# Edge pass of a graph layer: one of two one-hot column blocks, and one row selection, made by ScalarE instead of VectorE

## Chip, cores and metric

The kernel runs on 1 core of one Trainium2 chip. The metric is the device time of one execution in microseconds; the time of a kernel is the median of its runs.

## Reference

One graph transformer layer over 6250 nodes with 256 features and 100000 edges, sorted by destination. It has a layer norm, a graph attention (8 heads of 32), a linear attention with memory keys, and a mixture of 8 experts with the best 2. What the change touches is the graph attention:

```python
h = (x @ W.T).reshape(n, H, D)
h_src, h_dst = h[src], h[dst]
alpha = einsum(h_src, a_src) + einsum(h_dst, a_dst)
enc = relu(edge_attr @ edge_W.T + edge_b).reshape(-1, H, D)
alpha = alpha + sum(enc * h_dst, axis=-1)
alpha = where(alpha >= 0, alpha, 0.2 * alpha)
ex = exp(alpha - segment_max(alpha, dst)[dst])
attn = ex / maximum(segment_sum(ex, dst)[dst], 1e-10)
out = segment_sum(h_src * attn[..., None], dst) + bias
```

## The kernel before

`edge_pass` goes over the edges in 55 batches of 8 pairs. A pair `p` of batch `n` is 256 edges whose destinations are looked up in one tile of 128 nodes. Batches run in a loop of 12 batches a turn; the first three and the last few are written out. The engines work on three batches at once: for batch `n` (flag `new`) the edge encodings and the logits are made, for `n - 1` (`met`) the running maximum and the exponents, for `n - 2` (`old`) the weighted sums. Each batch goes through four quarters `q` of two pairs each, and each engine has its own order of work, written out by hand, with semaphores between them.

What each engine does in a quarter:

- PE (TensorE): `encode` (L850) multiplies the edge attributes of a pair into `ps_enc`; `fetch` (L863) multiplies the pair's one-hot columns (`onehot[half]`, four pairs to a half) with the tile's node rows `hd` and so fetches every edge's destination row; `collect` (L875) sums the weighted rows of batch `n - 2` by destination; in the last quarter come `turn_back` (L892, L894), in the first `meet_fades` (L901).
- ACT (ScalarE): `encoded` (L771) takes `ps_enc` through a relu into `enc`; `sources` (L784) copies the row numbers that the next gather uses; `distances` (L779) and `hot_rows` (L790) make the one-hot rows for `collect`, as relu(1 - |i - local|); in the last quarter `exponents` (L795) and `fades` (L799 to L804).
- DVE (VectorE): `weigh` (L960), `multiply` (L947, the product of `enc` and the fetched rows), `accumulate` (L970), `reduce` (L952), and the small steps of the maximum. `one_hot(n, 1)` (L938) compares `loc_row[1]`, the destinations of the second half of the batch's edges, with the row number; it stands in quarter 1 behind `weigh`. `one_hot(n + 1, 0)` closes a batch. `first_rows` (L1014) makes `row_sel`, which selects the rows that continue a tile, in quarter 3.
- POOL (GpSimd) gathers source rows (L746), with indices from `sources`.
- SP issues the other transfers in one order. In batch `n`: the four `hd` tiles of the first half (L709), each behind the `fetch` that read that buffer last (`hd_done`); then `bring_edges(n, 1)`, which brings `ea_t[1]` (L699) and `loc_row[1]` (L701, 128 rows of 2 KB, one row read for all partitions); then the masks (L716, 128 rows of 768 B); then the four tiles of the second half, and `bring_edges(n + 1, 0)`.

So `loc_row[1]` of batch `n` is issued behind `fetch(n - 1, 7)`, the last of the batch ahead. `multiply(n, p)` waits for `fetch(n, p)` and for `encoded(n, p)`; `encoded(n, p)` waits for `encode(n, p)` and for `multiply(n, p - 2)`.

Of the kernel before, what the change touches and what calls it, by code (L numbers as in the profile page):

```python
# [18 lines left out]
BF16 = mybir.dt.bfloat16  # L19
# [621 lines left out]
def edge_pass(nc, k):  # L641


    with ExitStack() as ctx:
# [22 lines left out]
        rise = sb("rise", [P, 1])  # L667
        fade = sb("fade", [P, 1])
        row_sel = sb("row_sel", [P, P])
        fade_by_h = sb("fade_by_h", [P, H])  # L670
        ps_hd = ps("ps_hd", [P, 4, 512])
        ps_enc = ps("ps_enc", [P, 2, C])
# [15 lines left out]
        shifted_ready, rise_ready, exp_ready, fade_ready, ex_turned = (  # L688
            sem("shifted_ready"), sem("rise_ready"), sem("p_exp_ready"), sem("fade_ready"), sem("ex_turned"))
        sel_ready, fade_spread, fade_met, faded = sem("sel_ready"), sem("fade_spread"), sem("fade_met"), sem("faded")  # L690
        weighted_ready, away_ready, onehot_f_ready, summed, added = (
            sem("weighted_ready"), sem("away_ready"), sem("onehot_f_ready"), sem("summed"), sem("added"))
        block = ctx.enter_context(nc.Block())
# [38 lines left out]
        @block.gpsimd  # L732
        def _(pool):
            for s in range(2):
                nc.gpsimd.memset(ea_t[s][:, :], 1.0).then_inc(set_up, 1)
            nc.gpsimd.memset(enc[:, :, :, :], 1.0).then_inc(set_up, 1)

            def gather(n, s):
                pool.wait_ge(weighted_ready, n * 4 + 1)
                pool.wait_ge(idx_ready, n + 1)  # L740
                pool.sem_inc(pool_seen, 1)
                for v in range(VB):
                    if v % 4 == 0 and v > 0:
                        pool.wait_ge(weighted_ready, n * 4 + (v // 4 + 1))
                        pool.sem_inc(pool_seen, 1)
                    pool.indirect_dma_start(rows[s][:, v, :], None, k.h_rows[:, :],  # L746
                                            bass.IndirectOffsetOnAxis(ap=src_idx[s][:, v:v + 1], axis=0)).then_inc(rows_in[s], 16)

            with pool.Fori(0, TURNS) as it:
                for j in range(LONG):  # L750
                    gather(it * LONG + j, j % 3)
            for n in range(LONG * TURNS, NBATCH):
                gather(n, n % 3)

        @block.scalar
        def _(act):
            act.sem_inc(hd_done, 4)
            act.sem_inc(enc_taken, 1)
            act.sem_inc(prod_done, 2)
            act.sem_inc(reduced, 2)  # L760
            act.sem_inc(shifted_ready, 3)
            act.sem_inc(logits_ready, 3)
            act.sem_inc(faded, 1)
            act.sem_inc(weighted_ready, 12)
            act.sem_inc(summed, 4)

            def encoded(n, p):
                w = n * PB + p
                act.wait_ge(enc_done, w + 1)
                act.wait_ge(prod_done, w + 1)  # L770
                nc.scalar.activation(enc[:, p % 2].rearrange("p v (h d) -> p v h d", d=HW)[:, :, :, 0:D],  # L771
                                     ps_enc[:, :, :].rearrange("p v (h d) -> p v h d", d=D), ACT.Relu).then_inc(enc_taken, 1)

            def distances(n, q, pair):
                for b in range(2):
                    v = 2 * pair + b
                    if b == 0 and pair == 0:
                        act.wait_ge(onehot_f_ready, n * 4 + (q + 1))
                    nc.scalar.activation(away[:, v, :], k.iota_row[:, :], ACT.Abs, scale=-1.0,  # L779
                                         bias=k.local_col[:, bass.ds(n * VB + (4 * q + v), 1)]).then_inc(away_ready, 1)  # L780

            def sources(n, s):
                act.wait_ge(logits_ready, n + 1)
                nc.scalar.copy(src_idx[s][:, :], k.src_col[:, bass.ds(n * VB, VB)]).then_inc(idx_ready, 1)  # L784

            def hot_rows(n, q):
                act.wait_ge(away_ready, n * VB + (4 * q + 4))
                act.wait_ge(summed, n * PB + (2 * q + 2))
                a = 4 * (q % 2)
                nc.scalar.activation(onehot_f[:, a:a + 4, :], away[:, :, :], ACT.Relu, scale=-1.0, bias=1.0).then_inc(onehot_f_ready, 1)  # L790

            def exponents(m):
                act.wait_ge(shifted_ready, m + 4)
                act.wait_ge(ex_turned, m + 1)
                nc.scalar.activation(ex_t[:, :], shifted[:, :], ACT.Exp).then_inc(exp_ready, 1)  # L795

            def fades(m):
                act.wait_ge(weighted_ready, m * 4 + 12)
                nc.scalar.activation(rise[:, :], ps_ends[:, 1:2], ACT.Relu, scale=-1.0, bias=best[:, 0:1]).then_inc(rise_ready, 1)  # L799
                act.wait_ge(rise_ready, m + 1)  # L800
                nc.scalar.activation(fade[:, :], rise[:, :], ACT.Exp, scale=-1.0).then_inc(fade_ready, 1)
                act.wait_ge(fade_ready, m + 1)
                act.wait_ge(fade_met, m + 1)
                nc.scalar.activation(fade_by_h[:, :], k.ident[:, 0:H], ACT.Copy, scale=fade[:, 0:1]).then_inc(fade_spread, 1)  # L804

            def batch(n, j, new, met, old, ahead):
                for q in range(4):
                    for pair in range(2):
                        if new:
                            encoded(n, 2 * q + pair)  # L810
                        if ahead and q == 0 and pair == 0:
                            sources(n + 1, (j + 1) % 3)
                        if met and q == 3 and pair == 1:
                            exponents(n - 1)
                        if old and q < 3:
                            distances(n - 2, q + 1, pair)
                        if met and q == 3:
                            distances(n - 1, 0, pair)
                    if old and q < 3:
                        hot_rows(n - 2, q + 1)  # L820
                    if met and q == 3:
                        hot_rows(n - 1, 0)
                        fades(n - 1)

            act.sem_inc(ex_turned, 1)
            act.sem_inc(fade_met, 1)
            act.sem_inc(onehot_f_ready, 1)
            for s in range(3):
                sources(s, s)
            batch(0, 0, True, False, False, False)  # L830
            batch(1, 1, True, True, False, False)
            batch(2, 2, True, True, True, True)
            with act.Fori(0, TURNS) as it:
                for j in range(LONG):
                    batch(it * LONG + (3 + j), j % 3, True, True, True, True)
            for n in range(TAIL, NBATCH):
                batch(n, n % 3, True, True, True, n < NBATCH - 1)
            batch(NBATCH, NBATCH % 3, False, True, True, False)
            batch(NBATCH + 1, (NBATCH + 1) % 3, False, False, True, False)

        @block.tensor
        def _(pe):
# [10 lines left out]
            def fetch(n, p):  # L853
                half = p // 4
                w = n * PB + p
                if p % 4 == 0:
                    pe.wait_ge(onehot_ready, n * 2 + (half + 1))
                pe.wait_ge(hd_in[p % 4], n * 32 + (16 * half + 16))
                pe.wait_ge(prod_done, w + 1)
                for v in range(2):  # L860
                    c = (p % 4) * EW + v * P
                    for i in range(3):
                        last = nc.tensor.matmul(ps_hd[:, 2 * (p % 2) + v, 0:ROW], onehot[half][:, c:c + P],  # L863
                                                hd[p % 4][:, i * ROW:(i + 1) * ROW], start=i == 0, stop=i == 2)
                last.then_inc(hd_done, 1)
# [67 lines left out]
        def _(dve):  # L933
# [75 lines left out]
                dve.wait_ge(best_step, m * 6 + 6)  # L1009
                nc.vector.tensor_tensor(shifted[:, :], ps_alpha[:, :], best[:, :], ALU.subtract).then_inc(shifted_ready, 1)  # L1010

            def first_rows(m):
                dve.wait_ge(fade_met, m + 1)
                nc.vector.tensor_scalar(row_sel[:, :], k.iota_row[:, :], k.first_at[:, bass.ds(m, 1)], None, ALU.is_equal).then_inc(sel_ready, 1)  # L1014

            def batch(n, j, turn, new, met, old, older):
                s, s1, s2 = j, (j + 2) % 3, (j + 1) % 3
                if older:
# [1 line left out]
                for q in range(4):  # L1020
                    if old and q % 2 == 0:
                        tiles = node_tiles(dve, k, n - 2, q // 2)
                    if old:
                        weigh(n - 2, q, s2)
                    if new and q == 1:
                        one_hot(n, 1)
                    for b in range(2):
                        if new:
                            multiply(n, 2 * q + b)
# [12 lines left out]
                        scans(n - 1, s1, turn if j > 0 else turn - 1)  # L1042
                    if met and q == 2:
                        across_visits(n - 1, s1)
                    if met and q == 3:
                        first_rows(n - 1)
                    if new:
                        reduce(n, q, s)
                    if new and q == 3 and not (isinstance(n, int) and n == NBATCH - 1):
# [1051 lines left out]
```

## Time and profile before

| what | value |
|---|---|
| median of 3 runs | 2666.03 us (2659.88 to 2666.28) |
| the profiled execution | 2663.1 us |
| its span, first to last instruction | 2661.4 us |
| busy over the whole span: PE, DVE, ACT, POOL | 2110.0, 1844.6, 1209.4, 1257.7 us |
| transfers of `loc_row` over the whole span | 110, of 256 KB each |
| first and last `loc_row` transfer issued at | 382.1 us, 1577.5 us |

The edge pass lies between some 380 and 1620 us of the span; stages before and behind it are not touched. Busy time is the sum over instructions with overlaps counted once. An instruction on DVE or ACT begins some tenths of a microsecond before the one ahead has ended, so the step from one start to the next is what it costs its engine, not its own duration.

### The profile page before, as it was taken

What the parts mean: (1) busy time and instruction counts of PE and PEld (TensorE: products, weight loads), DVE (VectorE), ACT (ScalarE), POOL (GpSimd) and SP (SyncE); (2) the same over time, 40 slices, a digit from 0 to 9 for tenths busy, and PEclk for the clock granted to TensorE, in tenths of its full rate; (3) what the DMA queues carried; (4) which work ended last, traced back from release to release, by engine and by line L of the source; (5) the groups of instructions that cost most, each with busy time, mean ns of one, the idle gap of its engine ahead of it and who ended that gap; (6) DMA issues with size and microseconds to landing.
All of it is one profiled execution on the core that took longest, in us unless ns stands there. A gap on an engine that the chain in (4) does not pass through costs nothing. (4 is left out here: it accounts for less than half of the span.)

```text
span 2661.4 us, 55294 instructions
## 1 busy us (share of the span) xinstructions
PE 2110.0 (79%) x12705; PEld 1687.7 (63%) x12706; DVE 1844.6 (69%) x4035; ACT 1209.4 (45%) x3132; POOL 1257.7 (47%) x1410
## 2 busy tenths in 40 slices
PE   0297757787777778777878785877999999999994
PEld 0165435555555555555555553767989888989983
DVE  3588969999899989998999998473333333333331
ACT  0065615555555555555555553543333333333331
POOL 3022027777667767776776750042334333333431
PEclk9998889999899999999999997578999999999997
DMA  6334058777677767776777764354222222222224
GB/s 161 98 140 138 3 171 249 218 215 212 189 216 211 213 191 212 218 212 193 213 217 208 215 177 124 119 163 134 34 36 36 34 34 36 34 34 36 36 34 112
DMA packets 235949, 367.77 MB, mean 138 GB/s; under 512 B 48143, under 2 KB 183835, under 8 KB 235481
## 3 DMA queue, kind: packets, MB, share of 16 engines
q0 software_dynamic: 63296, 159.73, 24.7%
q1 hardware_dynamic: 166077, 199.18, 24.4%
q10 hardware_dynamic: 6348, 6.40, 0.7%
q8 instruction: 72, 1.18, 0.2%
q14 instruction: 156, 1.28, 0.1%
HBM read 316.04 MB, written 61.97 MB: 142 GB/s over the span
## 5 line engine op out<-in xcount | busy, mean ns | idle before, releaser
L746 POOL DMA_INDIRECT rows<-h_rows,row_idx x880 | 844.3, 959 | 356.8 <-issue 245.6
L875 PE MATMUL ps_sum<-weighted,onehot_f 128*128 128x264 f32 x1760 | 465.5, 410 | 199.0 <-DVE arena L970 168.9
L771 ACT ACTIVATE enc<-ps_enc 128x512 f32<-128x512 f32 x440 | 262.6, 597 | 527.0 <-PE ps_enc L850 517.4
L875 PEld LDWEIGHTS ps_sum<-weighted,onehot_f 128*128 128x128 f32 x1760 | 310.7, 195 | 297.5 <-ACT onehot_f L790 159.8
L863 PE MATMUL ps_hd<-hd,onehot 128*128 128x264 bf16 x2640 | 376.9, 280 | 34.8 <-issue 17.2
L1874 PE MATMUL e_ps_ht<-e_rows_t,w_now 128*128 128x128 f32 x3360 | 400.0, 278 | 0.0
L1874 PEld LDWEIGHTS e_ps_ht<-e_rows_t,w_now 128*128 128x128 f32 x3360 | 385.1, 193 | 5.9 <-issue 0.2
L1836 POOL DMA_INDIRECT node_out<-e_out,node_row x105 | 181.6, 1730 | 421.8 <-ACT e_out L1918 332.3
L1884 PE MATMUL e_ps_y<-arena,hidden_t 128*128 x1680 | 380.0, 380 | 0.0
L1884 PEld LDWEIGHTS e_ps_y<-arena,hidden_t 128*128 128x128 f32 x1680 | 311.5, 190 | 38.9
L947 DVE TENSOR_TENSOR prod<-enc,ps_hd 128x528 f32<-128x528 f32 x440 | 306.5, 698 | 21.5 <-PE ps_hd L863 11.3
L863 PEld LDWEIGHTS ps_hd<-hd,onehot 128*128 128x128 bf16 x2640 | 256.9, 99 | 82.2 <-issue 36.3
L779 ACT ACTIVATE away<-iota_row,local_col 128x128 f32<-128x128 f32 x880 | 299.9, 391 | 0.2
L960 DVE TENSOR_TENSOR weighted<-rows,ps_misc 128x1056 f32<-128x1056 f32 x220 | 274.0, 1246 | 24.3 <-issue 12.1
L952 DVE TENSOR_REDUCE alpha<-prod 128x32 f32<-128x1056 f32 x220 | 274.0, 1245 | 0.1
L1980 DVE TENSOR_SCALAR hidden_t<-e_ps_ht,b_cols 128x128 f32<-128x128 f32 x420 | 118.3, 344 | 217.9 <-PE e_ps_ht L1874 217.9
L1918 ACT ACTIVATE e_out<-e_ps_y,row_weight 128x256 f32<-128x256 f32 x105 | 49.7, 473 | 401.6 <-PE e_ps_y L1884 401.6
L850 PE MATMUL ps_enc<-enc_w,ea_t 128*128 128x256 bf16 x880 | 172.1, 278 | 25.9 <-DMA ea_t<-ea_part_rows 13.5
L970 DVE TENSOR_TENSOR arena<-arena,ps_sum 128x264 f32 x440 | 185.9, 422 | 4.9 <-DVE arena L970 3.3
L1963 DVE TENSOR_SCALAR e_rows<-e_rows 128x256 f32<-128x256 f32 x106 | 43.7, 413 | 182.0 <-DMA e_rows<-x_rows,from_row_now 182.0
L1985 DVE COPY w_now<-w_t 128x1024 f32 x106 | 74.4, 702 | 132.7 <-issue 132.6
L1826 POOL DMA_INDIRECT e_rows<-x_rows,from_row_now x106 | 108.0, 1018 | 86.3 <-POOL from_row_now L1823 82.5
(358 smaller groups left out, 2693.5 us busy)
## 6 DMA issues: line engine op xcount, KB each, us to landing
hd<-hd_part_rows SPq DMA_DIRECT2D x440, 198.0 KB
loc_row<-local_rows SPq DMA_DIRECT2D x110, 256.0 KB
w_raw<-in_W SPq DMA_DIRECT2D x16, 1024.0 KB, 12.2
rows<-h_rows,row_idx POOLq DMA_INDIRECT x880
hd_part_rows<-h_parts SPq DMA_DIRECT2D x49, 198.0 KB, 2.0
h_rows<-h_row SPq DMA_DIRECT2D x49, 136.0 KB, 1.7
base_rows<-base_ring SPq DMA_DIRECT2D x49, 128.0 KB, 1.7
g_base<-base_rows SPq DMA_DIRECT2D x7, 896.0 KB
```

The source lines that it names most:

```text
L746: pool.indirect_dma_start(rows[s][:, v, :], None, k.h_rows[:, :], bass.IndirectOffsetOnAxis(ap=src_idx[s][:, v:v + 1], axis=0)).then_inc(r ...
L771: nc.scalar.activation(enc[:, p % 2].rearrange("p v (h d) -> p v h d", d=HW)[:, :, :, 0:D], ps_enc[:, :, :].rearrange("p v (h d) -> p v h ...
L779: nc.scalar.activation(away[:, v, :], k.iota_row[:, :], ACT.Abs, scale=-1.0, bias=k.local_col[:, bass.ds(n * VB + (4 * q + v), 1)]).then_i ...
L863: last = nc.tensor.matmul(ps_hd[:, 2 * (p % 2) + v, 0:ROW], onehot[half][:, c:c + P], hd[p % 4][:, i * ROW:(i + 1) * ROW], start=i == 0, s ...
L875: last = nc.tensor.matmul(ps_sum[p % 2][:, 0:ROW], onehot_f[:, b, :], weighted[:, b, :], start=v == 0, stop=v == 1)
L947: nc.vector.tensor_tensor(prod[:, b:b + 2, :], enc[:, p % 2], ps_hd[:, 2 * (p % 2):2 * (p % 2) + 2, 0:ROW], ALU.mult).then_inc(prod_done, 1)
L952: nc.vector.tensor_reduce(alpha[:, s, 4 * q:4 * q + 4, :].rearrange("p v h -> p (v h)"), heads(prod[:, b:b + 4, :].rearrange("p v c -> p ( ...
L960: nc.vector.tensor_tensor(weighted[:, b:b + 4, :].rearrange("p v (h d) -> p v h d", d=HW), rows[s][:, 4 * q:4 * q + 4, 0:ROW].rearrange("p ...
L970: nc.vector.tensor_tensor(k.acc[:, at, :], k.acc[:, at, :], ps_sum[p % 2][:, 0:ROW], ALU.add).then_inc(added, 1)
L1836: pool.indirect_dma_start(k.node_out[:, :], bass.IndirectOffsetOnAxis(ap=node_row[s][:, 0:1], axis=0), out[s][:, :], None, compute_op=ALU. ...
L1874: last = nc.tensor.matmul(ps_ht[n][:, m * P:(m + 1) * P], w1[s][:, 2 * a + n, m * P:(m + 1) * P], rows_t[s][:, a * P:(a + 1) * P], start=a ...
L1884: last = nc.tensor.matmul(ps_y[s][:, 0:C], hidden_t[s][:, m, :], k.w2_t[:, bass.ds(e * 4 + m // 2, 1), (m % 2) * C:(m % 2 + 1) * C], start ...
```

## The change

ACT takes over `one_hot(n, 1)`, as relu(1 - |loc_row - p|), in four instructions on 512 columns each: two Abs pieces behind `encoded(n, 0)` and `encoded(n, 1)` in quarter 0, two Relu pieces behind `encoded(n, 2)` and `encoded(n, 3)` in quarter 1. The first Abs piece waits for `loc_row[1]`. ACT also takes over `first_rows`, as two instructions behind `fades` at the end of quarter 3. DVE loses both. PE waits for the second half on a semaphore of its own. POOL makes the column of minus row numbers once.

```diff
@@ gpsimd
+            nc.gpsimd.tensor_scalar(minus_col[:, :], k.iota_col[:, :], -1.0, None, ALU.mult).then_inc(minus_ready, 1)
@@ scalar
+            def first_rows(m):
+                act.wait_ge(fade_met, m + 1)
+                nc.scalar.activation(from_first[:, :], k.iota_row[:, :], ACT.Abs, scale=-1.0, bias=k.first_at[:, bass.ds(m, 1)]).then_inc(sel_step, 1)
+                act.wait_ge(sel_step, m + 1)
+                nc.scalar.activation(row_sel[:, :], from_first[:, :], ACT.Relu, scale=-1.0, bias=1.0).then_inc(sel_ready, 1)
+
+            def one_hot_b(n, step):
+                part = slice((step % 2) * (HALF // 2), (step % 2 + 1) * (HALF // 2))
+                if step < 2:
+                    if step == 0:
+                        act.wait_ge(loc_in[1], n * 16 + 16)
+                    nc.scalar.activation(from_dest[:, part], loc_row[1][:, part], ACT.Abs, bias=minus_col[:, 0:1]).then_inc(dest_step, 1)
+                else:
+                    if step == 2:
+                        act.wait_ge(hd_done, n * PB + 4)
+                    act.wait_ge(dest_step, n * 2 + (step - 1))
+                    nc.scalar.activation(onehot[1][:, part], from_dest[:, part], ACT.Relu, scale=-1.0, bias=1.0).then_inc(onehot_b_ready, 1)
@@ scalar, batch
                         if new:
                             encoded(n, 2 * q + pair)
+                        if new and q < 2:
+                            one_hot_b(n, 2 * q + pair)
                         if ahead and q == 0 and pair == 0:
                             sources(n + 1, (j + 1) % 3)
...
                         fades(n - 1)
+                        first_rows(n - 1)
@@ tensor, fetch
-                    pe.wait_ge(onehot_ready, n * 2 + (half + 1))
+                    pe.wait_ge((onehot_ready, onehot_b_ready)[half], n + 1 if half == 0 else n * 2 + 2)
@@ vector
-            def first_rows(m):
-                dve.wait_ge(fade_met, m + 1)
-                nc.vector.tensor_scalar(row_sel[:, :], k.iota_row[:, :], k.first_at[:, bass.ds(m, 1)], None, ALU.is_equal).then_inc(sel_ready, 1)
-
...
-                    if new and q == 1:
-                        one_hot(n, 1)
...
-                    if met and q == 3:
-                        first_rows(n - 1)
```

## Rows read from the trace of the kernel before

**Rows 1.** Busy time of each engine (number of instructions), 600 to 1600 us.
```profile
600.00:1600.00 1000.00, 786.78 (x4683) 572.66 (x4684) 957.64 (x1717) 568.34 (x1493) 679.35 (x709) 0.98 0.72 206
```

**Rows 2.** Groups of instructions by line and form, 600 to 1600 us.
```profile
L938 DVE TENSOR_SCALAR onehot<-loc_row,iota_col 128x1024 bf16<-128x1024 bf16 x90 | 43.7, 486 | 0.0
...
L1014 DVE TENSOR_SCALAR row_sel<-iota_row,first_at 128x128 f32<-128x128 f32 x46 | 12.9, 281 | 0.0
```

**Rows 3.** Timeline of DVE, from 1000 us: start, duration, what, count.
```profile
1007.72 0.28 DVE L1014 TENSOR_SCALAR row_sel<-iota_row,first_at 128x128 f32<-128x128 f32 x1
1007.91 1.24 DVE L952 TENSOR_REDUCE alpha<-prod 128x32 f32<-128x1056 f32 x1
...
1010.75 0.70 DVE L947 TENSOR_TENSOR prod<-enc,ps_hd 128x528 f32<-128x528 f32 x1
...
1011.71 0.70 DVE L947 TENSOR_TENSOR prod<-enc,ps_hd 128x528 f32<-128x528 f32 x1
...
1016.00 0.48 DVE L938 TENSOR_SCALAR onehot<-loc_row,iota_col 128x1024 bf16<-128x1024 bf16 x1
1016.40 0.69 DVE L947 TENSOR_TENSOR prod<-enc,ps_hd 128x528 f32<-128x528 f32 x1
...
1017.35 0.69 DVE L947 TENSOR_TENSOR prod<-enc,ps_hd 128x528 f32<-128x528 f32 x1
...
1037.56 0.48 DVE L938 TENSOR_SCALAR onehot<-loc_row,iota_col 128x1024 bf16<-128x1024 bf16 x1
```

**Rows 4.** Timeline of ACT in the same stretch; in brackets idle time before.
```profile
1007.17 0.30 ACT L804 ACTIVATE fade_by_h<-ident,fade 128x8 f32<-128x8 f32 x1
1009.55 0.60 ACT L771 ACTIVATE enc<-ps_enc 128x512 f32<-128x512 f32 x1 [2.08 <-PE ps_enc L850]
1010.04 0.20 ACT L784 COPY row_idx<-src_col 128x16 uint32 x1
1010.13 0.69 ACT L779 ACTIVATE away<-iota_row,local_col 128x128 f32<-128x128 f32 x2
1010.88 0.60 ACT L771 ACTIVATE enc<-ps_enc 128x512 f32<-128x512 f32 x1
...
1015.30 0.60 ACT L771 ACTIVATE enc<-ps_enc 128x512 f32<-128x512 f32 x1
```

**Rows 5.** Timeline of SP's transfer queue in the same stretch.
```profile
1007.11 0.34 SPq L701 DMA_DIRECT2D loc_row<-local_rows  x1
1007.82 0.63 SPq L716 DMA_DIRECT2D visit_masks<-mask_rows  x1
```

**Rows 6.** Transfers of SP's queue, 1010.5 to 1011 us: packets, MB, share.
```profile
q1 hardware_dynamic: 68, 0.07, 38.6%
```

**Rows 7.** Transfers of SP's queue, 1011 to 1011.5 us.
```profile
q1 hardware_dynamic: 25, 0.02, 10.2%
```

**Rows 8.** Timeline of PE in the same stretch.
```profile
1004.42 0.84 PE L863 MATMUL ps_hd<-hd,onehot 128*128 128x264 bf16 x6
...
1009.13 0.38 PE L850 MATMUL ps_enc<-enc_w,ea_t 128*128 128x256 bf16 x2
...
1019.65 0.84 PE L863 MATMUL ps_hd<-hd,onehot 128*128 128x264 bf16 x6
```

**Rows 9.** Groups of ACT instructions by line and form, 600 to 1600 us.
```profile
L779 ACT ACTIVATE away<-iota_row,local_col 128x128 f32<-128x128 f32 x725 | 247.5, 391 | 0.0
...
L790 ACT ACTIVATE onehot_f<-away 128x512 f32<-128x512 f32 x181 | 114.0, 630 | 7.6
...
L795 ACT ACTIVATE ex_t<-shifted_sb 128x128 f32<-128x128 f32 x45 | 13.6, 301 | 0.0
```

**Rows 10.** Who waited for whom, 600 to 1600 us: sum, times, longest.
```profile
DVE weighted L960 <- issue: 12.1, 3, 4.7
...
DVE weighted L960 <- PE ps_misc L894: 5.9, 4, 1.5
```

More of the change, by code:

```diff
@@ L669, in edge_pass @@
         row_sel = sb("row_sel", [P, P])
+        from_first = sb("from_first", [P, P])
+        from_dest = sb("from_dest", [P, HALF], BF16)
+        minus_col = sb("minus_col", [P, 1])
         fade_by_h = sb("fade_by_h", [P, H])
@@ L690, in edge_pass @@
         sel_ready, fade_spread, fade_met, faded = sem("sel_ready"), sem("fade_spread"), sem("fade_met"), sem("faded")
+        sel_step, dest_step, onehot_b_ready, minus_ready = sem("sel_step"), sem("dest_step"), sem("onehot_b_ready"), sem("minus_ready")
         weighted_ready, away_ready, onehot_f_ready, summed, added = (
@@ L823, in batch @@
                         fades(n - 1)
+                        first_rows(n - 1)
+            act.wait_ge(minus_ready, 1)
             act.sem_inc(ex_turned, 1)
```

## The prediction

> **What bounds the kernel now.** The change is confined to the edge pass, so I read that stretch first by busy time per engine [rows 1]: DVE is busy 957.64 of 1000 us, PE 786.78, ACT 568.34. DVE sets the pace; ACT is idle 43% of the time. Next the groups by line show what DVE is to lose: a one-hot block of 486 ns and a row selection of 281 ns per batch [rows 2]. Those are durations; what DVE gets back is the step to the next start, read in its timeline: 1016.00 to 1016.40 for the block (0.40 us), 1007.72 to 1007.91 for the selection (0.19 us), so 0.59 us of a batch of 1037.56 - 1016.00 = 21.56 us [rows 3]. With 55 batches that is 32 us, the most the change can win as long as DVE is the bound. Whether it wins them is not a question of ACT's total but of where ACT stands when it is asked, so the rest is read from the timelines of ACT, SP and PE around one ordinary batch, n, whose quarter 0 begins at about 1009 us.
>
> **The new wait.** ACT finishes issuing `encoded(n, 0)` (start 1009.55) and is free for the next instruction at 1010.04 [rows 4]. There the change puts the first Abs piece, with a wait for `loc_row[1]` of batch n. SP issues this transfer only at 1007.11 [rows 5]; DVE looked at it at 1016.00 [rows 3], 8.9 us later, and now ACT looks 2.9 us later. The trace has no landing time for it, so I bound it by SP's queue. Behind `loc_row` stand only the masks, 128 packets of 768 B, issued at 1007.82 [rows 5]. From 1010.5 to 1011 the queue still moves 68 packets with 0.07 MB [rows 6], over 1 KB each, which 768 B packets alone cannot be: 2 KB packets of `loc_row` are among them. From 1011 to 1011.5 it is 25 packets with 0.02 MB [rows 7], about 0.8 KB each, so nearly all masks. The last row of `loc_row` arrives near 1011, and the semaphore follows. I take ACT's release at 1011.6, with ends of 1010.9 and 1012.0.
>
> The Trainium skill ("DMA: Bandwidth & Descriptors", Anatomy of one DMA) fits one transfer's time as about 2.0 us plus its bytes over 436 GB/s. For 256 KB that is an estimate of 2.6 us, a landing at 1009.7 and no wait at all; the rows above speak against it, as here the transfer stands in line behind other transfers. By it the time would be that of the second rival below.
>
> **What is behind the wait on ACT.** In order: `sources`, two `distances`, then `encoded(n, 1)`, for which DVE's `multiply(n, 1)` waits. From the release: 0.04 us to start (PE's `encode` ends at 1009.51 [rows 8], ACT starts at 1009.55); the Abs piece; 0.09 for `sources` (1010.04 to 1010.13); 0.59 for two `distances` (0.69 less the 0.10 by which ACT's instructions overlap); 0.60 for `encoded`; 0.04 to DVE [rows 4]. The Abs piece is not in the trace: 128 columns with a bias from memory take 391 ns, 512 columns take 630 and 128 take 301 with constants [rows 9], so 391 + 329 = 720 ns, a step of 0.62 us. Its ends are 0.49 (the step of `encoded`, 512 columns) and 1.18 (four single 128-column pieces at half of 0.59); it is nearest to the first. Sum: 0.04 + 0.62 + 0.09 + 0.59 + 0.60 + 0.04 = 1.98 us. So `multiply(n, 1)` starts at 1011.6 + 1.98 = 1013.58, where it started at 1011.71 [rows 3]: 1.87 us late, and DVE has nothing else to do in front of it.
>
> **Is it late in every batch?** The transfer's issue hangs on `fetch(n - 1, 7)`, over at 1005.26 [rows 8], which follows DVE's quarter 2 of batch n - 1; ACT's arrival hangs on `encode(n, 0)`, at 1009.13 [rows 8], which follows DVE's `accumulate` of quarter 3. No removed instruction lies between these, so the distances stay and the wait comes back each batch. The 0.19 us of the selection fall ahead of `multiply(n, 1)` and are swallowed by its wait. The 0.40 us of the block fall in quarter 1, behind it, and are won. Net: 1.87 - 0.40 = +1.47 us per ordinary batch.
>
> **The other pieces.** Each is priced at nothing, with its cover. The Relu pieces (a step of 0.53 each, 0.63 [rows 9] less 0.10): the first pushes `encoded(n, 3)`, which ended at 1015.90 [rows 4] and is needed at 1017.35 [rows 3], or 0.40 earlier by the removed block; 1.45 - 0.40 - 0.53 leaves 0.52 us. The second is needed at `fetch(n, 4)`, at 1019.65 [rows 8], over 3 us after `encoded(n, 3)`. The second Abs piece runs before PE has the next `encode` ready. The selection on ACT (steps of about 0.29 and 0.20) follows 1007.17 + 0.30 and lies in the 2.08 us in which ACT waits for PE [rows 4]. Without these covers, quarter 1 and the selection would add up to about 0.5 us each per batch. `sources` comes some 2 us later; the rows gathered with it are first used two batches on. POOL's one new instruction and the semaphores cost nothing that can be seen.
>
> **The sum.** Not every batch is ordinary. Over 1000 us DVE's `weigh` waits three times for some 4 us at a turn of the loop and four times for 1.5 us for PE [rows 10]; there the pass is held up anyway while the transfer lands. Of 55 batches I count 3 of the first kind, where the change wins 0.59, 5 of the second, where it comes out near nothing, and 47 ordinary ones: 47 x 1.47 - 3 x 0.59 = +67 us. Against the profiled execution, 2663.1, that is 2730; the median of the runs shown is 2.9 above that execution, so I forecast 2733. With the release at 1010.9 or 1012.0 the batch comes to +0.77 or +1.87, +34 or +86 us; the Abs piece's ends add -6 or +26. The likeliest case's own range is 2693 to 2775.
>
> **Rivals.**
>
> 1. ACT's added time is on the path as a whole. The Trainium skill ("ScalarE: Activation LUTs", Rules for kernel authors) tells to keep relu and other simple arithmetic on VectorE, as it is up to three times faster there on bf16. In rows: ACT needs 2 x 0.62 + 2 x 0.53 + 0.49 = 2.79 us for what cost DVE 0.59, and if ACT were the bound each batch would grow by 2.2, 55 x 2.2 = +121, to 2784. ACT's 43% idle time [rows 1] speaks against it; for it, that its idle time lies in stretches of about 2 us and the covers above may be thinner than I count.
> 2. The transfer is there in time, landing within 2.9 us of its issue, by 1010.04. Then the Abs piece alone still delays `encoded(n, 1)`: 1010.04 + 0.62 + 0.09 + 0.59 + 0.60 + 0.04 = 1011.98, 0.27 late, and with 0.40 won a batch gains 0.13, 55 batches 7 us: 2656, hardly to be told from no change. The point where nothing is won or lost is a release at about 1010.1. Rows 6 speak against it: packets still move half a microsecond later.
> 3. Faster: quarter 0 shifts its phase. If PE came to `fetch(n - 1, 7)` and `encode(n, 0)` earlier against DVE, so that both transfer and ACT were ready by some 1009.5, DVE would win its whole 0.59: 55 x 0.59 = 32 us, 2631. It needs SP's issue 2.1 us earlier (1011.6 down to 1009.5), and both of PE's steps hang on DVE's own, so I see nothing that moves them.
>
> **Chances and range.** Likeliest case 0.80, rival 1 0.08, rival 2 0.07, rival 3 0.05. About 0.3%, 8 us, is what a measurement of this kernel can tell from no change. So faster 0.05, same 0.07, slower 0.88. The range takes the likeliest case's own and reaches up to rival 1: 2693 to 2790; rivals 2 and 3 stay outside.
>
> **What would show it.** In the profile after: DVE waits at L947's successor for ACT's `enc` some 2 us once a batch (about 100 us in all, 1.87 plus the 0.19 it comes earlier), and ACT waits about 1.5 us a batch for the `loc_row` transfer at the first Abs piece; batches of about 23.0 us against 21.56; DVE's busy time lower by about 40 us (55 x 0.77); an Abs piece of about 720 ns. The forecast is wrong if ACT does not wait at the first Abs piece, if SP's issue moves against `encode(n, 0)`, or if `multiply(n, 1)` finds `enc` ready; it is too low if waits also appear at `multiply(n, 3)` or at PE's `fetch(n, 4)`.

## The result, and the profile after

The changed kernel takes 2781.30 us (median of 4 runs, 2778.46 to 2789.71) against 2666.16 of the kernel before, measured with it: a ratio of 1.044, 95% interval 1.0409 to 1.0471. A second measurement gave 2776.28 against 2667.89, 1.0408 (1.0388 to 1.0428). It is slower by 108 to 115 us, the way that was forecast and within the range, though the forecast had +67. The profiled execution took 2778.46 us, 115 more than the one before.

Busy time per engine in the changed kernel, 600 to 1600 us (columns as in [rows 1]):

```profile
600.00:1600.00 1000.00, 766.32 (x4290) 547.42 (x4288) 857.61 (x1479) 637.11 (x1604) 626.84 (x657) 0.93 0.68 190
```

DVE fell from 957.64 to 857.61 us busy [rows 1]: it was unloaded and now stands idle for 14% of the pass. ACT rose from 568 to only 637. The bound is no engine's total. Who waited for whom in that stretch (sum in us, times, longest):

```profile
DVE prod L974 <- ACT enc L776: 87.5, 40, 3.3
ACT from_dest L822 <- DMA loc_row<-local_rows: 70.5, 38, 2.9
...
DVE prod L974 <- PE ps_hd L890: 22.9, 36, 3.2
```

The first two rows are the forecast's chain: ACT waits for the transfer in 38 of some 41 batches, 1.86 us each time, and `multiply` (now L974) then waits for ACT, 2.19 us a time. The third was not forecast. One batch of it on three engines. ACT:

```profile
1012.04 0.60 ACT L776 ACTIVATE enc<-ps_enc 128x512 f32<-128x512 f32 x1 [1.54 <-PE ps_enc L877]
1015.00 0.72 ACT L822 ACTIVATE from_dest<-loc_row,minus_col 128x512 bf16<-128x512 bf16 x1 [2.36 <-DMA loc_row<-local_rows]
1015.62 0.19 ACT L789 COPY row_idx<-src_col 128x16 uint32 x1
1015.72 0.69 ACT L784 ACTIVATE away<-iota_row,local_col 128x128 f32<-128x128 f32 x2
1016.31 0.57 ACT L776 ACTIVATE enc<-ps_enc 128x512 f32<-128x512 f32 x1
```

SP's queue, with the transfer that ACT waits for:

```profile
1009.62 0.34 SPq L705 DMA_DIRECT2D loc_row<-local_rows  x1
```

DVE, same stretch:

```profile
1011.37 0.47 DVE L965 TENSOR_SCALAR onehot<-loc_row,iota_col 128x1024 bf16<-128x1024 bf16 x1
...
1013.67 0.42 DVE L997 TENSOR_TENSOR arena<-arena,ps_sum 128x264 f32 x1
1016.92 0.70 DVE L974 TENSOR_TENSOR prod<-enc,ps_hd 128x528 f32<-128x528 f32 x1 [2.83 <-ACT enc L776]
...
1021.93 0.70 DVE L974 TENSOR_TENSOR prod<-enc,ps_hd 128x528 f32<-128x528 f32 x1 [0.63 <-PE ps_hd L890]
...
1023.68 0.70 DVE L974 TENSOR_TENSOR prod<-enc,ps_hd 128x528 f32<-128x528 f32 x1 [0.70 <-PE ps_hd L890]
```

PE, same stretch:

```profile
1014.24 1.13 PE L902 MATMUL ps_sum<-weighted,onehot_f 128*128 128x264 f32 x4 [0.30 <-DVE arena L997]
1018.02 2.12 PE L902 MATMUL ps_sum<-weighted,onehot_f 128*128 128x264 f32 x4 [2.65 <-DVE arena L997]
...
1020.37 1.53 PE L890 MATMUL ps_hd<-hd,onehot 128*128 128x264 bf16 x6
```

Issued at 1009.62, the transfer lets ACT go at 1015.00, 5.4 us later; ACT had been free since about 1012.6. This is a long wait: over the 50 batches that wait for it, the median from issue to start is 4.9 us. `multiply(n, 1)` starts at 1016.92, right behind `encoded(n, 1)`. The wait passes on: `accumulate` on DVE comes late, so PE stands idle for 2.65 us in the middle of `collect`, and after that the same four matmuls take 2.12 us where they took 1.13, and `fetch` 1.53 where it took 0.84 [rows 8]. Busy time and granted clock around it (columns as in [rows 1]; the last three numbers are granted clock, DMA share and GB/s):

```profile
1009.00:1014.00 5.00, 4.37 (x29) 3.49 (x29) 5.00 (x8) 2.00 (x7) 3.82 (x4) 1.00 0.80 207
1015.40:1018.00 2.60, 0.00 (x0) 0.00 (x0) 1.08 (x3) 2.60 (x8) 1.07 (x2) 0.78 0.39 130
1018.00:1023.40 5.40, 5.38 (x20) 3.77 (x21) 4.26 (x7) 3.45 (x9) 3.72 (x5) 0.50 0.40 109
1025.00:1030.00 5.00, 4.14 (x26) 2.91 (x25) 4.93 (x10) 2.89 (x7) 2.48 (x3) 1.00 0.91 234
```

PE does nothing from 1015.4 to 1018.0; then the granted clock is 0.50 (1.2 GHz) for 5.4 us and 1.00 (2.4 GHz) again after it. In those 5.4 us DVE waits 0.63 and 0.70 us for `fetch(n, 2)` and `fetch(n, 3)`.

The whole pass is told by one row of the page, the idle time in front of `multiply`. Before:

```profile
L947 DVE TENSOR_TENSOR prod<-enc,ps_hd 128x528 f32<-128x528 f32 x440 | 306.5, 698 | 21.5 <-PE ps_hd L863 11.3 <-issue 8.4
```

After:

```profile
L974 DVE TENSOR_TENSOR prod<-enc,ps_hd 128x528 f32<-128x528 f32 x440 | 307.5, 700 | 155.9 <-ACT enc L776 119.2 <-PE ps_hd L890 28.2 <-issue 7.5
```

134.4 us more idle, less 55 x 0.59 = 32 us of removed steps, is 102 of the 115 us. Of the other 13, some 9 are the overlap that DVE loses at each wait: `accumulate` at 1013.67 occupied it for 0.42 us and not for the usual step of 0.34, so some 100 waits would cost about 8 us. DVE's busy time over the whole span bears this out: 1823.4 us here, 1814.5 in the kernel below that makes the same pieces in ACT's idle time and has no such waits. The last 4 are open.

### The profile page after: what moved, and what is told of

The parts are those of the page before. It is cut to its first block and busy times, and to the rows that moved or that the text cites. A ratio compares the mean times of both kernels' runs of the same rounds, so it can differ in the third digit from the quotient of the medians.

```text
span 2776.7 us, 55524 instructions
## 1 busy us (share of the span) xinstructions
PE 2167.8 (78%) x12705; PEld 1716.5 (62%) x12706; DVE 1823.4 (66%) x3925; ACT 1369.9 (49%) x3462; POOL 1251.7 (45%) x1411
## 5 line engine op out<-in xcount | busy, mean ns | idle before, releaser
L902 PE MATMUL ps_sum<-weighted,onehot_f 128*128 128x264 f32 x1760 | 497.9, 422 | 260.9 <-DVE arena L997 230.1
L902 PEld LDWEIGHTS ps_sum<-weighted,onehot_f 128*128 128x128 f32 x1760 | 317.8, 200 | 377.8 <-DVE arena L997 164.8
L890 PE MATMUL ps_hd<-hd,onehot 128*128 128x264 bf16 x2640 | 407.1, 295 | 25.2 <-issue 16.8
L974 DVE TENSOR_TENSOR prod<-enc,ps_hd 128x528 f32<-128x528 f32 x440 | 307.5, 700 | 155.9 <-ACT enc L776 119.2
L890 PEld LDWEIGHTS ps_hd<-hd,onehot 128*128 128x128 bf16 x2640 | 272.7, 105 | 87.6 <-issue 29.3
L987 DVE TENSOR_TENSOR weighted<-rows,ps_misc 128x1056 f32<-128x1056 f32 x220 | 274.3, 1247 | 22.8 <-issue 12.1
L877 PE MATMUL ps_enc<-enc_w,ea_t 128*128 128x256 bf16 x880 | 184.7, 295 | 33.0 <-DMA ea_t<-ea_part_rows 13.8
L877 PEld LDWEIGHTS ps_enc<-enc_w,ea_t 128*128 128x128 bf16 x880 | 80.3, 106 | 118.9 <-ACT enc L776 48.7
```

The lines of the kernel that those rows point to most:

```text
L877: last = nc.tensor.matmul(ps_enc[:, v, :], ea_t[half][:, c:c + P], k.enc_w[:, :], start=True, stop=True)
L902: last = nc.tensor.matmul(ps_sum[p % 2][:, 0:ROW], onehot_f[:, b, :], weighted[:, b, :], start=v == 0, stop=v == 1)
L974: nc.vector.tensor_tensor(prod[:, b:b + 2, :], enc[:, p % 2], ps_hd[:, 2 * (p % 2):2 * (p % 2) + 2, 0:ROW], ALU.mult).then_inc(prod_done, 1)
L987: nc.vector.tensor_tensor(weighted[:, b:b + 4, :].rearrange("p v (h d) -> p v h d", d=HW), rows[s][:, 4 * q:4 * q + 4, 0:ROW].rearrange("p ...
```

## The experiments

Two theories. The first: ACT waits at its first Abs piece for a transfer that is issued too late for that place, DVE waits for ACT, and PE's clock falls in the wait. The second: ACT's added instruction time (some 2.8 us a batch where DVE spent 0.59) is what counts.

**The Abs pieces later.** Both pieces behind `encoded(n, 1)`:

```diff
-                        if new and q < 2:
-                            one_hot_b(n, 2 * q + pair)
+                        if new and q == 0 and pair == 1:
+                            one_hot_b(n, 0)
+                            one_hot_b(n, 1)
+                        if new and q == 1:
+                            one_hot_b(n, 2 + pair)
```

> Both Abs pieces stand behind encoded(n, 1) instead of one behind each of the first two; all else as in the changed kernel. If the late loc_row transfer is the cause: ACT comes to the wait some 1.4 us later, about when the transfer lands, encoded(n, 1) is no longer behind it, DVE's wait for enc goes from some 110 us to under 15, TensorE's granted clock in the pass returns to about 0.97, and the removed DVE work is won: 2636 us (2626 to 2650). If ACT's added instruction time as a whole is the cause: the pieces are the same, so 2740 to 2781 us.

Measured: 2645.73 us, ratio 0.993 (0.9914 to 0.9947). The first piece moved behind `encoded(n, 1)` turns 115 us slower into 19 us faster, with the same work on ACT, and the granted clock from 600 to 1600 us is 0.97 again (0.93 in the changed kernel). Idle time in front of `multiply` and of the Abs pieces, whole pass:

```profile
L977 DVE TENSOR_TENSOR prod<-enc,ps_hd 128x528 f32<-128x528 f32 x440 | 306.4, 697 | 30.8 <-PE ps_hd L893 14.1 <-issue 8.3 <-ACT enc L776 8.0
...
L822 ACT ACTIVATE from_dest<-loc_row,minus_col 128x512 bf16<-128x512 bf16 x110 | 73.2, 713 | 30.4 <-DMA loc_row<-local_rows 30.3
```

ACT still waits 30 us for the transfer, but nothing that DVE needs soon stands behind that wait: 8.0 us for `enc` against 119.2. The second theory is out.

**The transfer earlier.** The pieces stay; SP brings `loc_row[1]` of batch n + 1 ahead of `bring_edges(n + 1, 0)`:

```diff
...
                 if not last:
+                    bring_locals_b(n + 1)   # waits for both Abs pieces of batch n
                     bring_edges(n + 1, 0)
...
```

> The pieces stay where the change put them; SP issues loc_row[1] of the next batch half a batch earlier, behind the Abs pieces that read the old one. If the late transfer is the cause: no wait for it, only the first Abs piece still stands ahead of encoded(n, 1), 0.27 us late against 0.40 won: 2656 us (2642 to 2672). If ACT's added time is the cause: no change from the 2781 us of the changed kernel.

Measured: 2660.99 us, ratio 0.9987 (0.9974 to 1.0).

```profile
L985 DVE TENSOR_TENSOR prod<-enc,ps_hd 128x528 f32<-128x528 f32 x440 | 306.6, 698 | 40.4 <-ACT enc L787 19.2 <-PE ps_hd L901 12.6 <-issue 8.7
...
L833 ACT ACTIVATE from_dest<-loc_row,minus_col 128x512 bf16<-128x512 bf16 x110 | 78.4, 712 | 2.8 <-DMA loc_row<-local_rows 2.8
```

With the transfer there, the wait for it is 2.8 us in the whole pass and the loss is gone. 19.2 us for `enc` remain, 0.35 a batch: the Abs piece itself, in front of `encoded(n, 1)`. So the place costs twice, by the wait and by the piece, and the wait is the large part. The Relu pieces stand where the change put them, and the waits for PE are back to 12.6 us, so these pieces do not cause them.

**The wait alone.** The kernel before, and in it only this:

```diff
                             encoded(n, 2 * q + pair)
+                        if new and q == 0 and pair == 0:
+                            act.wait_ge(loc_in[1], n * 16 + 16)
```

> The kernel before, with one thing added: ACT waits for loc_row[1] behind encoded(n, 0) and does nothing with it. If the late transfer is the cause: multiply(n, 1) is late by 1.87 less the 0.62 of the missing Abs piece, 1.25 us in 47 batches, +59 us, and up to +30 more from a lower TensorE clock and a later landing: 2725 to 2755 us. If ACT's added instruction time is the cause: 2666 us, no change.

Measured: 2750.46 us, ratio 1.0312 (1.029 to 1.0334). A wait that guards nothing costs 86 us. `multiply`, whole pass:

```profile
L949 DVE TENSOR_TENSOR prod<-enc,ps_hd 128x528 f32<-128x528 f32 x440 | 306.5, 697 | 106.0 <-ACT enc L771 82.5 <-PE ps_hd L865 12.6 <-issue 8.6
```

The 84.5 us more of idle time in front of `multiply` account for nearly all of it. Here too `fetch` for pair 2 or 3 takes over 1.2 us in 17 batches (28 in the changed kernel, none before), but DVE's wait for PE, 12.6 us against 11.3, hardly grows: these 86 us are the wait itself and hold next to nothing of the lower clock.

**The selection alone**, on ACT, with the block left on DVE (`first_rows` moved as in the change):

> The kernel before with the row selection alone on ACT; the one-hot block stays on DVE. If ACT has room at the end of quarter 3: DVE wins 0.19 us in 55 batches, 2656 us (2650 to 2662). If ACT's added time is on the path: its 0.5 us less 0.19, 2680 us.

Measured: 2659.92 us, ratio 0.9985 (0.9971 to 0.9998), 4 to 5 us faster where 10 were expected. It costs nothing; whether it wins the whole 0.19 us a batch is finer than this measurement.

**The selection back.** The changed kernel with `first_rows` on DVE again, measured twice:

> The changed kernel with the row selection back on DVE; the one-hot block stays on ACT in its four pieces. If DVE's wait for enc swallows what the selection gives back: no change from 2781 us, within 6. If the selection counts on its own: 0.19 us in 55 batches slower, 2791 us; if ACT's added time counts: faster, by up to 27 us.

Measured: 2768.64 us, ratio 1.0383 (1.0366 to 1.04); outside the 6 us of no change, in the direction of ACT's time. So it was run again beside the changed kernel on one chip.

> The changed kernel once more, on the same chip as the next two. If the 13 us between it and the kernel with the selection back on DVE were a difference between chips, the two agree within 6 us; if they are the kernel's, this one is 8 to 18 us slower.

> The kernel with the selection back on DVE, once more. By the lower clock: it should be 8 to 18 us faster than the changed kernel, with fewer batches in which fetch runs at the lower clock. By a difference between chips: the same time.

Measured: 2776.28 us (1.0408, 1.0388 to 1.0428) and 2770.71 us (1.039, 1.0371 to 1.041). On one chip they are 6 us apart and the intervals overlap: no difference that can be told. That agrees with a wait that swallows the selection's 0.19 us, but does not prove it to better than some 6 us. Nor did the lower clock show as expected: `fetch` for pair 2 or 3 took over 1.2 us in 23 batches of the changed kernel here and in 22 of this one.

**PE kept at work.** The changed kernel with extra matmuls where PE stands idle; their results are overwritten by `fetch(n, 2)`:

```diff
                         collect(n - 2, 2 * q)
+                        if new and q == 0:
+                            pe.wait_ge(prod_done, n * PB + 3)
+                            for i in range(FILL):   # FILL = 22
+                                nc.tensor.matmul(ps_hd[:, 0, 0:C], ea_t[0][:, 0:P], k.enc_w[:, :], start=True, stop=True)
                         collect(n - 2, 2 * q + 1)
```

> The changed kernel, with 22 extra matmuls of 256 columns on PE between the two halves of collect in quarter 0, where PE stands idle for some 2.6 us; their results are overwritten, the output is the same. If PE's idle time is what lowers TensorE's clock afterwards: fetch in quarter 1 keeps its 0.84 us, the 18.5 us that DVE waits for PE at multiply(n, 2) and (n, 3) go to under 5, and the time comes to 2760 us (2745 to 2772). If the slow matmuls have another cause: these waits stay, and the time is 2781 us or more.

Measured: 2763.58 us, ratio 1.0362 (1.0344 to 1.0379). PE in one batch, and DVE's wait in it:

```profile
963.76 2.56 PE L948 MATMUL ps_hd<-enc_w,ea_t 128*128 128x256 bf16 x22
966.16 1.06 PE L903 MATMUL ps_sum<-weighted,onehot_f 128*128 128x264 f32 x4
...
967.27 0.84 PE L891 MATMUL ps_hd<-hd,onehot 128*128 128x264 bf16 x6
```

```profile
964.96 0.70 DVE L979 TENSOR_TENSOR prod<-enc,ps_hd 128x528 f32<-128x528 f32 x1 [2.31 <-ACT enc L777]
```

Who waited, 600 to 1600 us:

```profile
DVE prod L979 <- ACT enc L777: 86.1, 51, 3.4
...
DVE prod L979 <- PE ps_hd L891: 7.4, 12, 1.1
```

The wait for ACT is in sum as before (86.1 to 87.5), PE's idle stretch is filled, `fetch` is back at 0.84 us, the granted clock from 600 to 1600 us is 0.98 (0.93 without the matmuls), and DVE's wait for PE falls from 22.9 to 7.4 us. PE's idle time is what lowered the clock here, and the lower clock is what made DVE wait for PE. By their ratios to the kernel before (1.0362 against 1.044 and 1.0408, with intervals apart) the kernel with added work is faster than the changed one, though the two were not timed on one chip. The matmuls have a cost of their own: where ACT's wait is short, they make PE late for `encode(n, 2)`, and `multiply(n, 3)` waits for `enc`, in 17 batches and 8.3 us over the pass.

> Both edits at once: the selection back on DVE and 22 extra matmuls in PE's wait. If the selection on ACT costs only through TensorE's clock, it makes no difference once PE is kept at work: 2764 us, as with the matmuls alone (within 5). If it costs in another way, the two gains add: about 2751 us.

Measured: 2767.26 us, ratio 1.0366 (1.0345 to 1.0387), near the time with the matmuls alone; but against 2770.71 without them the gain here is 3 us and not resolved. So the clock's part of the loss is 3 to 18 us by total time, while its waits are plain in the trace.

**The same work in ACT's idle time.** `loc_row[1]` is brought one batch ahead; both Abs pieces for batch n + 1 stand at the end of quarter 2 of batch n, both Relu pieces at the end of quarter 3:

```diff
...
+                    if new and not (isinstance(n, int) and n == NBATCH - 1):
+                        for h in HALVES:          # (1,): the second half alone
+                            if q == 2 * h:
+                                apart(n + 1, h)   # two Abs pieces
+                            if q == 2 * h + 1:
+                                columns(n + 1, h) # two Relu pieces
...
```

> Same work on ACT as the changed kernel, for the next batch and in ACT's idle time: loc_row[1] is loaded a batch ahead, both Abs pieces stand at the end of quarter 2, both Relu pieces at the end of quarter 3. If position is all: no wait for the transfer, none for enc, and all 0.59 us of a batch are won: 2636 us (2628 to 2648). If ACT's added time counts: over 2666.

Measured: 2639.14 us, ratio 0.9901 (0.9885 to 0.9918). Two successive blocks on DVE:

```profile
1014.24 0.48 DVE L989 TENSOR_SCALAR onehot<-loc_row,iota_col 128x1024 bf16<-128x1024 bf16 x1
...
1035.21 0.48 DVE L989 TENSOR_SCALAR onehot<-loc_row,iota_col 128x1024 bf16<-128x1024 bf16 x1
```

The batch is 20.97 us, exactly 21.56 less 0.59 [rows 3]; both are also the medians over their passes. 27 us of the 32 are won.

**Both blocks.** The same with `HALVES = (0, 1)`, and nothing of either block on DVE:

> As the one before, and the first half's block too goes to ACT (Abs pieces at the end of quarter 0, Relu pieces at the end of quarter 1), so DVE loses another 0.40 us a batch and PE's fetch(n, 0) no longer waits for it. If DVE stays the bound: 0.99 us in 55 batches, 2612 us (2605 to 2630). If ACT's 20 us of work a batch no longer fit between the due times: 2640 us or more.

Measured: 2639.37 us, ratio 0.99 (0.9883 to 0.9917): nothing won by the second block. ACT does the work in time (804.72 of 1000 us busy, 17 us a batch); DVE's next wait took its place (600 to 1600 us):

```profile
DVE weighted L1015 <- PE ps_misc L949: 29.5, 44, 2.1
```

The removed block had covered PE's way from `collect` through `turn_back` to `weigh`. So `turn_back` was moved ahead of the second half of `collect` in quarter 3:

```diff
                         collect(n - 2, 2 * q)
+                    if met and q == 3:
+                        turn_back(n - 1)
+                    if old:
                         collect(n - 2, 2 * q + 1)
-                    if met and q == 3:
-                        turn_back(n - 1)
```

> Both blocks on ACT in its idle time, and PE does turn_back ahead of the second half of collect in quarter 3, not behind it, so that weigh(n - 1, 0) need not wait for it. If that wait (29.5 us in 1000 us of the kernel with both blocks moved) is all that kept the second block's gain: 2639 less up to 33 us, 2610 to 2622 us. If PE's work in quarter 3 as a whole is the bound by then: the wait moves to multiply(n, 0) for fetch(n, 0), and the time stays at 2635 to 2640 us.

Measured: 2629.00 us, ratio 0.9882 (0.9864 to 0.99), the fastest of all, 32 us under the kernel before, though its interval overlaps the last two. Who waited, 600 to 1600 us:

```profile
DVE prod L1003 <- PE ps_hd L918: 26.9, 44, 2.9
```

Of the wait for `turn_back` 1.4 us are left. It mostly moved on to `multiply(n, 0)` for `fetch(n, 0)`, as the second expectation had it, and the time came out between the two.

## Why the prediction was right, and where it was mis-sized

**The place and the wait: right.** ACT waits at the first Abs piece, DVE at `multiply(n, 1)`, nearly every batch. The wait alone makes 86 us, an earlier transfer takes the loss away, and so does a later piece.

**The total: in the range, and in part by luck.** 2781.30 us lies above the likeliest case's own range, 2693 to 2775 (2694 to 2778 with the 2.9 us that the forecast itself includes). It is in the stated range only because that was drawn up to rival 1, whose 2784 us came out of another mechanism. The profiled executions are 115 us apart where +67 was forecast. The missing 48 us are in the main three terms: 22 of longer waits for ACT, 17 of waits for PE, 9 of lost overlap.

**Landing: too early.** The forecast had ACT released 4.5 us after the issue and a wait of 1.56 us; the wait was 1.86 us on average, and the release a median of 4.9 us after the issue, the late end of what the forecast allowed (1012.0). So rival 2, which needs it within 2.9 us, is out. The fit that the Trainium skill ("DMA: Bandwidth & Descriptors", Anatomy of one DMA) has for one transfer issued by GpSimd would make 2.6 us of it, as an estimate; for this one, in SP's queue behind others, the measured 4.9 us decides.

**The number of batches: right.** 47 waits of 1.87 + 0.19 us, 97 us, were forecast. The trace has 48 waits of more than 1.3 us at `multiply(n, 1)`, of 2.42 us on average, and a few short ones; for `enc` it is 119.2 us over the pass. So these 22 us come in the main from the length of the wait and not from the count. What follows the release was right: from the Abs piece's start to `multiply(n, 1)` it is 1.92 us (1015.00 to 1016.92), forecast 1.94.

**What is late next: missed.** The step "the other pieces" counted only ACT's and PE's order of work in quarter 1, at a constant clock. There PE works at 1.2 GHz after its idle stretch, which takes DVE's wait for PE from 11.3 to 28.2 us. That was named as a sign of a forecast too low (waits at `multiply(n, 3)`), but not priced. DVE's lost overlap at each wait, about 9 us, was not priced either: its busy time was to fall by about 40 us, a sum of durations, and fell by 21 (1844.6 to 1823.4); with the steps of 0.59 us it could fall by 32 at most. So the batches came to a median of 23.9 us and not 23.0.

**The piece's price: right.** An Abs piece takes 715 ns, forecast 720, a Relu piece 622, forecast 630. Groups of the changed kernel, 600 to 1600 us:

```profile
L822 ACT ACTIVATE from_dest<-loc_row,minus_col 128x512 bf16<-128x512 bf16 x83 | 59.3, 715 | 70.5 <-DMA loc_row<-local_rows 70.5
L827 ACT ACTIVATE onehot<-from_dest 128x512 bf16<-128x512 bf16 x82 | 51.0, 622 | 0.0
```

**The covers: right.** The Relu pieces and the selection cost nothing that can be told where the transfer is early. `sources` does come late, and POOL, which never waited for it before, now waits in nearly every batch (whole pass):

```profile
POOL rows L751 <- ACT row_idx L789: 115.5, 50, 5.1
```

But the idle time in front of `weigh`, which uses the gathered rows, is 22.8 us against 24.3 before, so this cover held.

**Rival 1, ACT's time as a whole: out.** The Trainium skill ("ScalarE: Activation LUTs", Rules for kernel authors) would leave relu and simple arithmetic on VectorE. By instruction the runs agree: 2 x 715 + 2 x 622 ns against 486 [rows 2]. But with DVE the bound and ACT idle 43% of the time [rows 1], moving it wins 27 us (2639.14) once it stands in the right place.

## What to carry to other kernels

Moving work to a less busy engine also moves its waits, and what stands behind a wait there waits with it (86 us here): ask when the input lands against when the new engine arrives there, and who waits for what stands behind it. Put the moved work in that engine's idle stretch, with its input brought a turn ahead. And price a wait with what follows it: where a stall leaves TensorE idle, its lower clock afterwards can put PE on the path.

## What the runs showed of the hardware

A wait with no instruction behind it that needs the data still blocks all of ACT's later work: 86 us here. And 22 added matmuls a batch made the kernel faster or at least no slower, by holding the granted clock (0.98 against 0.93 from 600 to 1600 us): after 2.65 us of no matmul it was 0.50 for the next 5.4 us, and with the stretch filled `fetch` kept its 0.84 us.
